# Attention scores with the keys' high and low parts side by side, two accumulator banks per quarter

### What is the reference?

```python
kv_c = kv @ W_kvc;  q_c = q @ W_dq                      # q is the layer-normalised x
q_nope = q_c @ W_uq;  q_rope = rope(q_c @ W_qr);  k_rope = rope(kv_c @ W_kr)
k_nope = kv_c @ W_uk;  v = kv_c @ W_uv
scores = (q_nope . k_nope + q_rope . k_rope) / sqrt(HD + R)
scores = where((k_ids <= seg) & (k_ids >= seg - 8), scores, -1e30)
x = x + (softmax(scores) @ v) @ W_o
logits = layernorm(x) @ w_gate; two experts a token, weights softmax(top_logits)
x = x + sum_k weight_k * (silu(xf @ wi_0[e]) * (xf @ wi_1[e])) @ wo[e]
```

### What does the change do?

- Scores: the keys' high and low parts lie side by side in `kvT_2`. The query's high part meets both in one product of 256 columns, with the low key's part of the sum in a region of its own. A quarter takes two banks, and there are two such slots in place of four single banks. VectorE adds the second region in a pass of its own.
- `qa6` and `qa7` of a group are made at the group's own start, after the second and third quarter of scores, in place of the end of the group before.
- The beginning: the rotary weights are loaded and split earlier, masks and constants are made earlier, and `qa6` and `qa7` are left to the first group; the loop starts after fewer waits.
- The map from tiles to experts is worked out with one tile per partition and turned by three matmuls, in place of rows of 608 elements on one partition.

```diff
-BODY_NAMES = """pt00 pt01 ... qa4 qa5 rk
-    qa6 qa7""".split()
+BODY_NAMES = """qa6 qa7 pt00 pt01 ... qa4 qa5
+    rk""".split()
...
-        ps = [top.enter_context(nc.psum_tensor(f"bank{k}", [P, 512], F32)) for k in range(8)]
-        S_BANK, WO_BANK = ps[0:4], ps[4]
+        slots = [top.enter_context(nc.psum_tensor(f"scores{k}", [P, HQ, 2, L], F32)) for k in range(2)]
+        ps = [slots[k // 2][:, 2 * (k % 2):2 * (k % 2) + 2].rearrange("p h a k -> p (h a k)") for k in range(4)]
+        ps += [top.enter_context(nc.psum_tensor(f"bank{k}", [P, 512], F32)) for k in range(4, 8)]
+        WO_BANK = ps[4]
...
-        kvT_hi = sb("kvT_hi", [P, GT], F32R)
-        kvT_lo = sb("kvT_lo", [P, GT], F32R)
+        kvT_2 = sb("kvT_2", [P, GB, 2, L], F32R)
...
             load_small()
+            load_rope()
             load_up(0)
-            load_rope()
...
-            def scores(g, s, c):
-                if s == 0:
+            def scores(u, r, g, s, c):
+                if s == 0 and c < NQ - 1:
                     for i in (2 * c, 2 * c + 1):
                         k, n = U_BODY.earlier(f"qa{i}", g)
                         pe.wait_ge(drained[k], n)
-                else:
-                    pe.wait_ge(masked, g * (GB * NQ) + (c + 1))
+                elif s == 0:
+                    for i in (2 * c, 2 * c + 1):
+                        wait_drained(pe, u, f"qa{i}", r)
+                pe.wait_ge(masked, g * (GB * NQ) + (s * NQ + c + 1))
                 tok = slice(s * L, (s + 1) * L)
-                o = S_BANK[c]
-                for j in range(HQ):
+                o = slots[c % 2]
+                for j in (0, 2):
                     h = c * HQ + j
-                    oj = o[:, j * L:(j + 1) * L]
-                    if j % 2 == 0:
-                        two = o[:, j * L:(j + 2) * L]
-                        r_hi, r_lo = qr_hi[:, h // 2, tok], qr_lo[:, h // 2, tok]
-                        three(two, r_hi, r_lo, flat(kz_hi[:, s]), flat(kz_lo[:, s]), True, False)
-                    ins = three(oj, q_abs[c][:, 0, j, tok], q_abs[c][:, 1, j, tok], kvT_hi[:, tok], kvT_lo[:, tok],
-                                False, True)
+                    for k in (j, j + 1):
+                        pe.matmul(flat(o[:, k]), q_abs[c][:, 0, k, tok], flat(kvT_2[:, s]), start=(k == j), stop=False,
+                                  skip_group_check=True)
+                    r_hi, r_lo = qr_hi[:, h // 2, tok], qr_lo[:, h // 2, tok]
+                    three(o[:, j:j + 2, 0, :], r_hi, r_lo, kz_hi[:, s], kz_lo[:, s], False, False)
+                    for k in (j, j + 1):
+                        ins = pe.matmul(o[:, k, 0, :], q_abs[c][:, 1, k, tok], kvT_2[:, s, 0, :], start=False,
+                                        stop=True, skip_group_check=True)
                 ins.then_inc(score_ready, 1)
...
             def group(u, r, g, more):          # TensorE
-                scores(g, 0, 0)
-                scores(g, 0, 1)
-                scores(g, 0, 2)
-                scores(g, 0, 3)
+                scores(u, r, g, 0, 0)
+                scores(u, r, g, 0, 1)
+                absorbed(u, r, 6)
+                scores(u, r, g, 0, 2)
+                absorbed(u, r, 7)
+                scores(u, r, g, 0, 3)
                 probs_turn(u, r, g, 0, 0)
...
             def row_max(g, s, c):              # VectorE
-                dve.scalar_tensor_tensor(out=probs[:, hs, :], in0=S_BANK[c][:, :].rearrange("p (h k) -> p h k", h=HQ),
+                dve.scalar_tensor_tensor(out=probs[:, hs, :], in0=slots[c % 2][:, :, 1, :],
                                          scalar=rstd1[:, bass.ds(g * GB + s, 1)],
                                          in1=outside[s][:, :].unsqueeze(1).to_broadcast([P, HQ, L]),
+                                         op0=ALU.mult, op1=ALU.add).then_inc(low_added, 1)
+                dve.wait_ge(low_added, n)
+                dve.scalar_tensor_tensor(out=probs[:, hs, :], in0=slots[c % 2][:, :, 0, :],
+                                         scalar=rstd1[:, bass.ds(g * GB + s, 1)], in1=probs[:, hs, :],
                                          op0=ALU.mult, op1=ALU.add).then_inc(masked, 1)
-                dve.wait_ge(masked, n)
+                dve.wait_ge(masked, n + 2)
                 dve.tensor_reduce(negmax[:, hs], probs[:, hs, :], AX_X, ALU.max, negate=True).then_inc(max_done, 1)
...
             def group(hs, u, r, g, more):      # VectorE
                 row_max(g, 0, 0)
+                absorbed(hs, u, r, 6)
                 row_max(g, 0, 1)
                 normalise(g, 0, 0)
+                absorbed(hs, u, r, 7)
                 row_max(g, 0, 2)
                 invert(g, 0, 1)
                 row_max(g, 0, 3)
...
-            chain(dve.tensor_tensor(t_ge[:, :, :], tile_no.unsqueeze(1).to_broadcast([1, E, AHEAD]),
-                                    by_tile(begins[:, :]), ALU.is_ge))
-            dve.tensor_reduce(t_exp[:, :], by_expert(t_ge), AX_X, ALU.add)
+            chain(dve.tensor_scalar(t_ge[:, :], begins[:, :], tile_no, None, ALU.is_le))
+            dve.tensor_reduce(t_exp[:, :], t_ge[:, :], AX_X, ALU.add)
...
+            dve.wait_ge(map_turned, 1)
+            for k, to in enumerate((exp_of, wait_of, col_of)):
+                ins = dve.tensor_copy(to[:, :], ps[0][0:1, k * P:k * P + AHEAD])
+            ins.then_inc(map_ready, 1)
```

More of the change, by code:

```diff
@@ L59 @@
 PADCOL = E * SLOTS
-C_ID, C_COS, C_SIN, C_KPOS, C_TOK, C_IOTA8, C_PAD, C_TILE = (int(n) for n in np.cumsum(
-    [0, P, R, R, L + LOOKBACK, 4, 8, 1]))
-C_END = C_TILE + AHEAD
+C_ID, C_COS, C_SIN, C_KPOS, C_TOK, C_IOTA8, C_PAD, C_TILE, C_LANDED, C_END = (int(n) for n in np.cumsum(
+    [0, P, R, R, L + LOOKBACK, 4, 8, 1, 1, 1]))
+assert AHEAD <= P
 def constant_table():
@@ L82, in constant_table @@
     t[:, C_PAD] = T + p
-    t[:, C_TILE:C_END] = np.arange(AHEAD)
+    t[:, C_TILE] = p
+    t[:, C_LANDED] = 8 * (p + p % 2)
     return t, (p[:, None] < p[None, :]).astype(f32)
@@ L125, in done @@
         return r * self.per + (self.first + self.at[name] + 1)
-BODY_NAMES = """pt00 pt01 pv00 pt02 pv01  pt03  pv02 qc pv03 pt10 qr00 pt11 pv10 pt12 kv qt00
-    qr01 pv11 pt13 pv12 qr10 qt01 pv13 kvc qr11 qt10 xt0 krt qt11 qa0 qa1 qa2 xt1 qa3 lg qa4 qa5 rk
-    qa6 qa7""".split()
+BODY_NAMES = """qa6 qa7 pt00 pt01 pv00 pt02 pv01  pt03  pv02 qc pv03 pt10 qr00 pt11 pv10 pt12 kv qt00
+    qr01 pv11 pt13 pv12 qr10 qt01 pv13 kvc qr11 qt10 xt0 krt qt11 qa0 qa1 qa2 xt1 qa3 lg qa4 qa5
+    rk""".split()
 OWN_KINDS = ("pt", "pv", "xt", "lg", "rk")
@@ L137 @@
     qt11 wa5 wa6 wa7 wb4 qa0 wb5 qa1 wb6 wb7 wa8 wa9 wa10 wa11 wb8 qa2 wb9 qa3 wb10 qa4 wb11 qa5 wa12 wa13
-    wa14 wa15 wb12 qa6 wb13 qa7 wb14 wb15""".split()
-PRO_SPLITS = """wkvc ctx x wdq kv qc kvc wqr0 wqr1 wa0 wa1 wa2 wa3 krt wb0 qt00 wb1 qt01 wb2 qt10 wb3 wa4
+    wa14 wa15 wb12 wb13 wb14 wb15""".split()
+PRO_SPLITS = """wkvc ctx x wdq kv wqr0 wqr1 qc kvc wa0 wa1 wa2 wa3 krt wb0 qt00 wb1 qt01 wb2 qt10 wb3 wa4
     qt11 wa5 wa6 wa7 wb4 qa0 wb5 qa1 wb6 wb7 wa8 wa9 wa10 wa11 wb8 qa2 wb9 qa3 wb10 qa4 wb11 qa5 wa12 wa13
-    wa14 wa15 wb12 qa6 wb13 qa7 wb14 wb15""".split()
-LAST_NAMES = [n for n in BODY_NAMES if n[:2] in OWN_KINDS]
+    wa14 wa15 wb12 wb13 wb14 wb15""".split()
+LAST_NAMES = [n for n in BODY_NAMES if n[:2] in OWN_KINDS or n in ("qa6", "qa7")]
 TURN_AT = {n[:2] + n[3]: i % 3 for i, n in enumerate(n for n in BODY_NAMES if n[:3] in ("pt0", "pv0"))}
@@ L316, in xattn_moe_program @@
         listed = sb("listed", [P, PADCOL + 1, 2], I32)
[L317 to L324, removed]
+        cnt_i = sb("cnt_i", [P, E], I32)
+        cnt_f = sb("cnt_f", [P, E], F32)
+        begins = sb("begins", [P, E], F32)
+        ends = sb("ends", [P, E], F32)
+        t_ge = sb("t_ge", [P, E], F32)
+        t_at = sb("t_at", [P, 2, E], F32)
+        t_exp = sb("t_exp", [P, 1], F32)
+        t_beg = sb("t_beg", [P, 1], F32)
+        t_end = sb("t_end", [P, 1], F32)
+        t_new = sb("t_new", [P, 1], F32)
+        t_map = sb("t_map", [P, 3], F32)
         exp_of = sb("exp_of", [1, AHEAD], I32)
         col_of = sb("col_of", [1, AHEAD], I32)
-        t_new = sb("t_new", [1, AHEAD], F32)
-        t_even = sb("t_even", [1, AHEAD], F32)
         wait_of = sb("wait_of", [1, AHEAD], I32)
@@ L332, in xattn_moe_program @@
         wos = sb("wos", [P, E * WO], F32)
-        t_ge, t_at = (wi[0:1, EARLY * WI + i * E * AHEAD:EARLY * WI + (i + 1) * E * AHEAD].bitcast(F32)
-                      .rearrange("p (e t) -> p e t", e=E) for i in range(2))
         xg = [[sb(f"xg{s}{k}", [P, D], F32) for k in range(2)] for s in range(2)]
@@ L380, in xattn_moe_program @@
         score_ready = sem("score_ready")
+        low_added = sem("low_added")
         masked = sem("masked")
@@ L408, in xattn_moe_program @@
         map_step = sem("map_step")
+        map_made = sem("map_made")
+        map_turned = sem("map_turned")
         map_ready = sem("map_ready")
@@ L597, in _ @@
```

(104 more changed lines are left out.)

### Where does the old version spend its time?

One profiled execution on the slowest core, in us unless ns is written; L12 is line 12 of the kernel. 1 busy time (PEld: TensorE's weight loads), 2 busy tenths in 40 slices (PEclk: granted clock), 3 DMA queues, 4 the chain that ended last, 5 costly groups with the idle time before them and its releaser, 6 DMA issues.

```text
span 1640.5 us, 32641 instructions
## 1 busy us (share of the span) xinstructions
PE 1552.2 (95%) x9600; PEld 1356.0 (83%) x9601; DVE 1165.5 (71%) x2417; ACT 753.0 (46%) x2001; POOL 502.4 (31%) x656
## 2 busy tenths in 40 slices
PE   6899999999999999999999999999983999999994
PEld 5689898988989898988989898988963878778883
DVE  5777776777768777777768677777765856666663
ACT  3455354535355353535445453535442634444442
POOL 2112121112212121122212111221203767666664
PEclk8999999999999999999999999999995999999997
DMA  9111110110111111110110111010304755566654
GB/s 323 33 39 40 45 58 32 45 51 32 45 39 38 45 58 38 38 51 32 45 45 34 49 51 48 29 51 19 102 32 160 204 106 102 104 105 114 114 102 78
DMA packets 71466, 113.77 MB, mean 69 GB/s; under 512 B 8336, under 2 KB 34192, under 8 KB 71440
## 3 DMA queue, kind: packets, MB, share of 16 engines
q0 software_dynamic: 18928, 39.66, 13.4%
q1 hardware_dynamic: 52512, 73.79, 13.3%
HBM read 76.92 MB, written 36.50 MB: 69 GB/s over the span
## 4 chain that ended last, share of the span: by engine, by line
PE 80%; issue 5%; DVE 4%; DMA 3%; POOLq 2%; POOL 2%; ACT 2%; DVEq 0%; ACTq 0%; SPq 0%
PE bank L629 22%; PE bank L630 21%; PE bank L631 21%; PE bank L763 4%; DMA rows_out<-ysb,ids 2%; PE bank L801 2%; PE bank L694 1%; PE bank L693 1%; PE bank L682 1%; PE bank L956 1%; DMA xg<-xn_rows,idg 1%; PE bank L673 1%; PE bank L672 1%; PE bank L792 1%; POOLq L1898 1%
## 5 line engine op out<-in xcount | busy, mean ns | idle before, releaser
L1018 ACT ACTIVATE tT_hi<-bank 128x512 fp32r<-128x512 f32 x256 | 152.4, 596 | 228.6 <-PE bank L763 167.4
L1034 ACT ACTIVATE probs<-probs,negmax 128x128 f32<-128x128 f32 x512 | 199.0, 391 | 98.3 <-DVE negmax L1299 96.8
L1842 POOL TENSOR_TENSOR rotc<-rotc,rots 128x256 f32<-128x256 f32 x64 | 47.2, 738 | 584.6 <-DVE rots L1344 584.6
L1259 DVE TENSOR_TENSOR tT_lo<-bank,tT_hi 128x512 fp32r<-128x512 f32 x256 | 174.1, 687 | 49.2 <-ACT tT_hi L1018 46.9
L629 PE MATMUL bank<-Bo_hi,tT_hi 128*128 128x512 f32 x512 | 205.0, 400 | 0.2 <-DVE tT_lo L1259 0.2
L630 PE MATMUL bank<-Bo_lo,tT_hi 128*128 128x512 f32 x512 | 202.4, 395 | 0.0
L631 PE MATMUL bank<-Bo_hi,tT_lo 128*128 128x512 f32 x512 | 202.1, 395 | 0.0
L1934 POOL DMA_INDIRECT rows_out<-ysb,ids x72 | 127.6, 1772 | 79.1 <-DMA rows_out<-ysb,ids 26.4
L630 PE MATMUL bank<-kvT_lo,q_abs 128*128 128x128 f32 x512 | 141.5, 276 | 0.0
L631 PE MATMUL bank<-kvT_hi,q_abs 128*128 128x128 f32 x512 | 140.7, 275 | 0.0
L1294 DVE SCALAR_TENSOR_TENSOR probs<-bank,rstd,outside 128x512 f32<-128x512 f32 x128 | 95.6, 747 | 52.9 <-PE bank L631 52.9
(11 more groups left out here) (246 smaller groups left out, 4463.2 us busy)
## 6 DMA issues: line engine op xcount, KB each, us to landing
xn<-x_t SPq DMA_DIRECT2D x16, 512.0 KB, 3.6
xin<-x SPq DMA_DIRECT2D x16, 512.0 KB, 4.3
x<-x SPq DMA_DIRECT2D x32, 256.0 KB, 2.5
rows_out<-x SPq DMA_DIRECT2D x32, 256.0 KB, 2.0
xn_rows<-xn SPq DMA_DIRECT2D x32, 256.0 KB, 2.0
wi<-L_ffn_wi SPq DMA_DIRECT2D x16, 512.0 KB, 4.5
xn<-ctx SPq DMA_DIRECT2D x15, 512.0 KB, 3.6
up_r<-W_up SPq DMA_DIRECT2D x4, 1024.0 KB, 13.4
```

Source lines behind the costliest of these rows:

```text
L1018: act.activation(dst, o[:, n0:n1], ACT.Copy).then_inc(hi_done, 1)
L1034: ins = act.activation(probs[:, h, :], probs[:, h, :], ACT.Exp, bias=negmax[:, h:h + 1], accum_out=rowsum[:, h:h + 1])
L1259: ins = dve.tensor_tensor(dst, o[p0:p1, n0:n1], hi_part.bitcast(F32), ALU.subtract)
L1842: pool.tensor_tensor(c_[:, :, 0:h], c_[:, :, 0:h], s_[:, :, h:R], ALU.subtract).then_inc(rot_done, 1)
```

### How fast was the old version?

| | us |
|---|---|
| median of three runs | 1651.88 |
| the profiled execution | 1642.21 |
| its span | 1640.5 |
| TensorE busy | 1552.2 (95%) |
| VectorE busy | 1165.5 (71%) |
| ScalarE busy | 753.0 (46%) |
| GpSimd busy | 502.4 (31%) |
| TensorE busy in the beginning, 0 to 60 us | 44.4 |
| TensorE busy between 600 and 1160 us (attention) | 555.6 of 560 |
| VectorE busy in the same stretch | 416.0 of 560 |
| TensorE busy between attention and experts, 1226 to 1260 us | 7.1 of 34 |

### What was predicted before the run?

TensorE's issue time was taken to set the attention group's period of 73.4 us. From 1652 us, +10 for the groups, -3 for the map and -7 for the beginning gave 1652; it said 1651 us, range 1620 to 1680.

### Faster or slower?

Change in run time: +1.5%.

The changed kernel takes 1673.84 us (median of four runs, 1671.17 to 1678.41) against 1649.86 us before: a ratio of 1.015, 95% interval 1.0115 to 1.0185. The profiled execution after took 1671.17 us, its span is 1669.4 us.

What follows compares the result with a forecast made beforehand.

Steps and rivals of the forecast that it cites:

- The other outcome it named: Attention loop: waits at a group's beginning hide in unseen slack, half of 56 us stays, 1615 us; chance of faster 0.37.
- Two heads' scores fall from 1.03 to about 0.81 us of TensorE.: Attention scores: four of six narrow products become two wide ones, 0.22 us less a pair, 56 us off TensorE over 256 pairs.
- VectorE pays 0.75 us for each of 128 quarters: Attention scores: second VectorE pass, 96 us or 6 us a group; four passes, 3.1 us, fall in the nearly gapless beginning.
- The third quarter waits for the first quarter's passes, the fourth for the last query part: Group's beginning: with two slots for four, TensorE cannot run ahead; the normalised quarter afterwards comes about 2 us later.
- The first projection comes 1.5 us later against the same start.: Group's first output projection: delayed 1.5 us by VectorE's added passes, against a slack of 1.6 us before the change.
- The two remaining quarters give back 0.9 us: Rest of the group after the first projection: 0.9 us returned, leaving +0.6 us a group, +10 us in all.
- The ends give 10 us.: Outside the attention loop: the map by partition saves 3 us, the reordered beginning with fewer waits about 7 us.

### Why was the prediction wrong?

It forecast 1651 us (1620 to 1680), no net change, and the kernel became 24 us slower (ratio 1.015). The measured time lies inside the range; the forecast of no change did not hold. The other outcome it named, half of the wide products' saving kept and 1615 us, pointed the other way.

The main cause: the second pass of VectorE over each quarter of scores. With that pass left out and all else as changed, the kernel took 1616.11 us in place of 1673.84, 58 us less; with the last two query parts also put back at the end of the group before, it took 1604.28 us without the pass and 1669.74 with it, 65 us. By the starts of its matmuls TensorE saves 3.3 us of 73.4 a group with the wide products, and the pass takes back 3.26 (75.42 against 72.16 us a group) mostly in waits. The new place of the two query parts adds 0.4 us a group to that (75.42 against 75.02), and the beginning and map, worth 12 us by the medians, don't cover the rest.

Point by point:

- *Two heads' scores fall from 1.03 to about 0.81 us of TensorE.* Right: 0.82 us. Products of 128 columns start about 0.11 us apart and those of 256 about 0.12.
- *VectorE pays 0.75 us for each of 128 quarters, and what counts is the gapless stretch at a group's start, not its average share.* Right: a pass takes 0.75 us, 0.78 from start to start, and in the changed kernel's trace VectorE shows no idle time from 897.00 to 913.31, where a group's ranking (small bf16 matmuls, once a group) is at 892.70. The Trainium skill ("VectorE: DVE Perf Modes", section "Why PSUM operands drop a tier") says that fp32 operands in PSUM leave VectorE only its plain speed. The trace fits: both passes read the scores from PSUM and take the same 0.75 us for 512 columns; no run has such a pass at another speed.
- *The third quarter waits for the first quarter's passes, the fourth for the last query part.* Right: 0.94 and 1.87 us in that group. But most of the second wait isn't the pass: with the pass left out it is still 1.49 us a group, and the same with the old scores, since the part's way over ScalarE and VectorE now stands just ahead of its use. The pass adds the 0.4 us by which VectorE comes late to it. The Trainium skill ("PSUM — Partial Sum Buffer", section "Engine vs sequencer instructions") says that the queues of VectorE, ScalarE and GpSimd are strict FIFO. The trace agrees: the split of that part had its input by 902.4 us and came after the normalisation, at 902.75, with no idle time on VectorE between.
- *The first projection comes 1.5 us later against the same start.* A little short: from the ranking to it, 17.81 us before (878.01 to 895.82) and 19.64 after (892.70 to 912.34), 1.8 us.
- *The two remaining quarters give back 0.9 us, so +0.6 us a group, +10 us in all.* This is the step that failed. TensorE's part of the quarters does run 0.8 us shorter, yet from the first projection to the next ranking the group takes 0.16 us more than before (55.78 for 55.62) and not 0.9 less. But second passes also sit on a second path, those of the second sequence's second and third quarters: row maxima, exponentials, and behind them in ScalarE's order the high part of the fourth weighted sum, then its split on VectorE, on which the fourth projection waits 0.93 us. Between the fourth and the fifth product with the values the group takes 11.02 us where it took 10.25, and not 0.41 less. With the two query parts at their old place that wait is there all the same (0.94 us), and without the second pass it is not. A group at full clock is 2.0 us longer, and the 15 distances between rankings 35 us: 30 from the 2.0 us, 1 more in the last group (67.44 for 64.35), and 4 in groups in which TensorE's clock fell (last section). Of the 25 us above the forecast of 10 about 16 come from this step and 5 from the one before it.
- *The ends give 10 us.* By the traces 8.5 us at the beginning (3.9 to 9.6 in the six kernels that have it), and 1.1 us from the last ranking to the first gathered tile's matmul, where 3 had been put down for the map; the rest of the expert stage was 3.4 us longer in this trace, which isn't explained. The kernel with only these two parts of the change was 12 us faster by the medians.

The fourth projection's path after, on ScalarE (timeline): the exponentials of the second sequence's third quarter and what stands behind them.

```profile
925.82 0.40 ACT L1054 ACTIVATE probs<-probs,negmax 128x128 f32<-128x128 f32 x1 [3.14 <-DVE negmax L1322]
...
927.39 0.57 ACT L1038 ACTIVATE q_hi<-bank 128x512 fp32r<-128x512 f32 x1
927.86 0.57 ACT L1038 ACTIVATE tT_hi<-bank 128x512 fp32r<-128x512 f32 x1
```

and the split that answers to it on VectorE (timeline after), just ahead of the projection at 930.15:

```profile
927.99 0.69 DVE L1278 TENSOR_TENSOR q_lo<-bank,q_hi 128x512 fp32r<-128x512 f32 x1 [2.20 <-ACT q_hi L1038]
928.60 0.17 DVE L1327 RECIPROCAL rinv<-rowsum 128x4 f32<-128x4 f32 x1
928.80 0.69 DVE L488 TENSOR_TENSOR probs<-probs,rinv 128x512 f32<-128x512 f32 x1
929.41 0.68 DVE L1278 TENSOR_TENSOR tT_lo<-bank,tT_hi 128x512 fp32r<-128x512 f32 x1
```

ScalarE had waited 3.14 us for the row maxima. The high part of the weighted sum came after them in its order, and the split last in VectorE's, done at 930.09. Before the change the same split and projection stood like this (timelines of VectorE and TensorE before):

```profile
910.21 0.68 DVE L1259 TENSOR_TENSOR tT_lo<-bank,tT_hi 128x512 fp32r<-128x512 f32 x1
...
913.29 0.48 PE L629 MATMUL bank<-Bo_hi,tT_hi 128*128 128x512 f32 x1
```

The split was done at 910.89, 2.4 us ahead of the projection. That was the slack of this path; counted from the group's first projection (895.82 before, 912.34 after) the split ends 2.7 us later than it did, and TensorE would come 0.8 us earlier.

The costs don't add. With the old scores, moving the two query parts to the group's start costs 26 us (1639.49 to 1665.94); with the wide scores and one pass 12 us (1604.28 to 1616.11); with two passes 4 us (1669.74 to 1673.84), since there, with the parts at the old place, TensorE's other waits for VectorE are 17.5 us longer. The wide scores with two passes cost 30 us at the old place and 8 at the new one.

What stays open: the last stage, from the last ranking to the end, took between 404 and 413 us in the seven profiled executions, with the waits for gathered tiles differing; so differences of some us between single spans aren't read here. A kernel in which the low part is added without a pass on VectorE, one with other work of VectorE moved out of the stretch, or one with two passes and more than two slots wasn't tried, so what the two slots add to the pass isn't known.

### What carries over to other kernels?

Where a change takes work from the busiest engine and gives some to another, lay both engines' orders side by side in the stretch where it acts: an engine at 71% of the span can be without a gap just there, and each added piece then delays everything behind it in its order. Follow every path that passes through the added work, also the ones through a third engine, until the next place where the busiest engine has waited before or has little slack. And test by itself each part of a change that looks free: moving two query parts cost 26 us alone, and 4 us inside the full change.

### What did the runs show of the hardware?

TensorE's granted clock fell in some groups of the changed kernel, though no single wait in the attention loop is over 2.2 us. Two windows in one group after; columns: window, its length, busy time (and instructions) of TensorE, of its weight loads, VectorE, ScalarE and GpSimd, granted clock, share of DMA, GB/s:

```profile
370.00:374.00 4.00, 2.11 (x15) 1.91 (x14) 3.86 (x8) 2.76 (x13) 1.41 (x2) 0.91 0.01 1
374.00:378.00 4.00, 4.00 (x27) 4.00 (x26) 2.77 (x5) 0.86 (x3) 1.03 (x1) 0.66 0.00 0
```

TensorE had waited 0.94 and 1.89 us (until 368.28 and 373.25), and then ran part of the time at 1.2 and not 2.4 GHz: two wide products took 0.79 us there where they take 0.50 after the same wait in other groups. Of the 14 groups ahead of the last, seven show a mean granted clock of 0.98 and took 75.7 to 76.7 us; the other seven show 1.00 and took 75.4 to 75.5. In sum the lower clock cost 4 us. Before, all 14 show 1.00.

What brings it down isn't settled. With old scores and the two query parts at the group's start, where the only longer wait in a group is one of 1.49 us, two of the 14 groups fell to 0.98 and took 76.4 us for 74.8. With the wide scores and one pass the same wait of 1.49 us stood in every group and none fell, and none fell either with two passes and the query parts at the old place, where the waits of a group were 0.96 us at most.
